# Attention and mixture-of-experts layer on one core: two of the four probability transposes move behind the output projection

**Profiler page.** The page is one execution under the profiler, slowest core; times in us unless marked ns, Lnnn a source line. Parts: engine busy times, 40 slices in busy tenths (PEclk is TensorE's granted clock), DMA queues, the critical chain, the costliest instruction groups (busy, mean ns, idle before and its releaser), DMA issues.

```text
span 1065.7 us, 19618 instructions
## 1 busy us (share of the span) xinstructions
PE 1014.2 (95%) x7006; PEld 934.0 (88%) x7006; DVE 754.8 (71%) x2119; ACT 663.3 (62%) x1415; POOL 395.2 (37%) x480
## 2 busy tenths in 40 slices
PE   7799999999999999999999899998999999999995
PEld 6689888888878898888888799997999999999884
DVE  6778766787776787667777654347645778788894
ACT  5877767777767776677777542333334566666683
POOL 2544454545364445444554400000370122322232
PEclk8999999999999999999999999999999999999998
DMA  9500000000000000000002106664573232232231
GB/s 285 141 2 16 2 15 16 11 6 16 15 2 16 15 17 1 16 16 1 17 11 80 36 31 225 228 228 155 195 251 82 42 60 41 42 59 41 35 46 20
DMA packets 51376, 67.44 MB, mean 63 GB/s; under 512 B 9168, under 2 KB 47056, under 8 KB 50128
## 3 DMA queue, kind: packets, MB, share of 16 engines
q1 hardware_dynamic: 44128, 56.74, 16.6%
q0 software_dynamic: 7152, 9.46, 5.6%
HBM read 42.79 MB, written 23.40 MB: 62 GB/s over the span
## 4 chain that ended last, share of the span: by engine, by line
PE 69%; issue 10%; DVE 10%; ACT 5%; POOL 5%; DVEq 0%; DMA 0%; POOLq 0%; ACTq 0%
PE scores L1440 6%; PE scores L1441 5%; PE scores L1442 5%; PE shared L1440 5%; PE shared L1442 5%; PE shared L1441 5%; PE flip L1523 5%; PE summed L1440 4%; PE summed L1441 4%; PE summed L1442 4%; PE mixed L1440 3%; PE mixed L1441 3%; PE mixed L1442 3%; PE flip L1440 3%; PE flip L1442 3%
## 5 line engine op out<-in xcount | busy, mean ns | idle before, releaser
L531 POOL TENSOR_TENSOR probs<-probs,rinv 128x256 f32<-128x256 f32 (+3 forms) x252 | 177.1, 734 | 175.9 <-DVE rinv L992 175.9
L968 DVE CUSTOM_DVE_ANT_0 probs<-scores,mask 128x256 f32<-128x256 f32 (+3 forms) x252 | 118.9, 489 | 74.6 <-issue 74.6
L659 ACT ACTIVATE probs<-probs,nbias,rq 128x256 f32<-128x256 f32 (+3 forms) x252 | 164.0, 652 | 0.0
L595 POOL DMA_INDIRECT out<-y,meta x39 | 66.4, 1704 | 191.8 <-DVE y L1279 187.0
L514 POOL TENSOR_TENSOR rq<-ssq,power 128x4 f32<-128x4 f32 x80 | 82.2, 1028 | 97.5 <-DVE ssq L977 97.5
L883 DVE TENSOR_TENSOR pT_lo<-flip,pT_hi 128x512 fp32r<-128x512 f32 x160 | 103.8, 681 | 20.3 <-ACT pT_hi L665 20.1
L883 DVE TENSOR_TENSOR ew_lo<-resident,ew_hi 128x1024 fp32r<-128x1024 f32 (+3 forms) x114 | 112.8, 991 | 1.0 <-ACT ew_hi L675 0.8
L665 ACT ACTIVATE pT_hi<-flip 128x512 fp32r<-128x512 f32 x160 | 88.8, 595 | 20.9 <-PE flip L1523 20.5
L675 ACT ACTIVATE ew_hi<-resident 128x1024 fp32r (+6 forms) x114 | 97.8, 873 | 4.9 <-PE shared L1442 2.5
L675 ACT ACTIVATE h_hi<-h 128x512 fp32r<-128x512 f32 (+1 forms) x96 | 53.7, 559 | 69.5 <-DVE h L1021 69.5
L1440 PE MATMUL scores<-kT_hi,qT_lo 128*128 128x128 f32 (+3 forms) x256 | 88.6, 346 | 8.1 <-DVE rowmax L968 5.1
(11 more groups left out here) (243 smaller groups left out, 3364.3 us busy)
## 6 DMA issues: line engine op xcount, KB each, us to landing
resident<-experts SPq DMA_DIRECT2D x9, 1920.0 KB, 8.5
slots_dram<-rows_out SPq DMA_DIRECT2D x2, 2120.0 KB, 18.7
xb<-x2n_dram SPq DMA_DIRECT2D x16, 256.0 KB, 7.1
out<-y SPq DMA_DIRECT2D x16, 256.0 KB, 2.2
xb<-slots_dram SPq DMA_DIRECT2D x16, 256.0 KB, 3.2
x_tok<-x SPq DMA_DIRECT2D x16, 128.0 KB, 2.5
probs<-Wq SPq DMA_DIRECT2D x8, 256.0 KB, 6.1
wo_raw<-Wo SPq DMA_DIRECT2D x4, 512.0 KB, 8.8
```

What stands on the lines that cost most here:

```text
L531: pool.tensor_tensor(row, row, scale, ALU.mult).then_inc(s_probs, 1)
L595: pool.indirect_dma_start(out=out, out_offset=bass.IndirectOffsetOnAxis(ap=meta[:, r, EXPERTS:META].bitcast(mybir.dt.int32), axis=0), in_= ...
L659: nc.scalar.activation(row, row, ACT.Exp, bias=nbias[:, u, h:h + 1], scale=rq[:, s % KV, h:h + 1], accum_out=rowsum[:, u, h:h + 1]).then_i ...
L968: nc.vector.tensor_tensor_reduce(out=probs_of(s, h), in0=scores[p % 2][:, 0:n_keys], in1=mask[:, SEQ - n_keys:SEQ], scale=1.0, scalar=-3.0 ...
```

**Starting point.**

- median of 3 runs: 1066.79 us (1065.37 to 1068.11)
- the profiled execution's own time: 1067.48 us
- its span in the profile: 1065.7 us
- TensorE busy (matmuls): 1014.2 us, 95% of the span
- VectorE busy: 754.8 us, 71%
- ScalarE busy: 663.3 us, 62%
- GpSimd busy: 395.2 us, 37%
- chain that ended last, by engine: PE 69%, issue 10%, DVE 10%, ACT 5%, POOL 5%

**Task.**

```python
x = x + attn(layernorm(x))     # 16 query heads, 4 key heads, head size 128
x = x + ffn(layernorm(x))      # 8 experts, top 2 of them, and 2 shared ones

q = rms_norm((x @ Wq).reshape(B, S, 16, 128), gq)
k = rms_norm((x @ Wk).reshape(B, S, 4, 128), gk)     # each repeated for 4 query heads
v = (x @ Wv).reshape(B, S, 4, 128)
attn = softmax(where(causal, q @ k.T * scale, -inf))
out = (attn @ v).reshape(B, S, 16 * 128) @ Wo
```

**Change tried.** In each step the flips of the third and fourth tile of keys are issued behind `project_out` (key heads 0 to 2) or behind the middle fill (key head 3), directly ahead of the late fill, if there is one, and the mixes. Only TensorE's order changes; it differs in the 30 steps of this loop in which the mixed tile has three or four tiles of keys. The programs of the other engines are unchanged.

```diff
                 elif t:
                     project_out(t - 1, g)
-                for j in range(2, keys):
-                    flip_tile(m, j)
                 if g == KV - 1:
                     for f in middle(s):
                         fill(f)
                 elif t:
                     project_out(t - 1, g)
+                for j in range(2, keys):
+                    flip_tile(m, j)
                 for f in late(s):
                     fill(f)
                 for j in range(keys):
                     mix(m, j)
```

**Forecast.** TensorE, busy 95% of the span, was taken to bound the attention steps. Gains of 4.6 and about 1.5 us, 6.1 us, less 2.8 us lost, made 3.3 us, of which 2.8 us was kept: 1064.0 us, range 1059.5 to 1069.0 us.

**After the run.** About level: a run takes 0.37% less time than it did.

| | before | after |
|---|---|---|
| median, 8 runs each | 1068.07 us | 1063.79 us |
| lowest to highest | 1065.37 to 1068.70 us | 1060.57 to 1066.08 us |
| span of the profiled execution | 1065.7 us | 1060.7 us |

The ratio is 0.9963, 95% interval 0.9949 to 0.9977: 0.37% faster, 4.3 us by the medians.

The account below looks back on a forecast made before the run.

Parts of the forecast that it names:

- the main gain: Key head 3: flips behind the projection end the third mix's wait; four steps gain 0.45 us, four 0.7 us: 4.6 us.
- the class of over 0.3%: Whole kernel: faster by over 0.3%, chance 0.43; within 0.3% had 0.40, slower 0.17.
- The wait for a bank: Flips waited 3.2 us in twelve waits for a bank; later flips find it free, about 1.5 us gained.
- The loss: Key heads 0 to 2: uncovered pT_lo latency costs 2 us in eight three-tile steps, ScalarE's later work 0.8 us: 2.8 us.
- ScalarE being late: Key heads 0 to 2: ScalarE's exp, copy and squares come later, 0.1 us in eight steps, 0.8 us lost.
- The strongest way to the other side: ScalarE and VectorE end steps about 0.8 us behind; scores wait for row maxima in most of 30 steps: about 1071 us.
- The 0.5 us held back: Of the 3.3 us net gain only 2.8 us was kept, as some waits would move rather than vanish.

**Why the prediction was right, point by point.**

The forecast was 1064.0 us, 2.8 us less than the 1066.8 us known then; the measured time was 1063.79 us, 4.3 us less than the 1068.07 us of the same comparison. The direction and the mechanism of the main gain held; some sizes were off. That the two times agree within 0.2 us is luck: the gain was put 1.5 us too small, and the median of the kernel before came out 1.3 us higher with eight runs than with three. The change of 0.37% is only just in the class of over 0.3%, which had a chance of 0.43; its interval, 0.23% to 0.51%, reaches into the next.

The terms used here: a step serves one tile of queries and one key head (0 to 3). In it TensorE transposes the probabilities, one "flip" for each of the one to four tiles of keys, into one of two PSUM banks; ScalarE copies a flip as `pT_hi`, VectorE makes `pT_lo` from it, and a "mix" of three matmuls uses both. A "fill" is a projection, or the transposes of one, for a later step, and ScalarE copies it too. The change issues the third and fourth flip later, directly ahead of the mixes or of a late fill in front of them. The lengths of steps were read from profiles, from the last mix matmul of one step to that of the next.

**The main cause: two engines with opposite orders in key head 3.** The prediction said that ScalarE copies the fill ahead of the flip, while TensorE issued the flip ahead of the fill, so that the third mix waits 0.7 us for a flip that has long been done. The timeline of the kernel before has it, in a step of key head 3 with three tiles:

```profile
260.34 0.60 PE L1523 MATMUL flip<-ident,probs 128*128 128x128 f32 x4
...
262.36 0.60 ACT L642 ACTIVATE q_tok<-shared 128x512 f32<-128x512 f32 x1 [2.43 <-PE shared L1442]
...
262.86 0.59 ACT L665 ACTIVATE pT_hi<-flip 128x512 fp32r<-128x512 f32 x1
...
263.48 0.69 DVE L883 TENSOR_TENSOR pT_lo<-flip,pT_hi 128x512 fp32r<-128x512 f32 x1 [1.28 <-ACT pT_hi L665]
```

The flip ended at 260.94 and its copy began at 262.86, behind that of the fill; the third mix could start only at 264.23, 0.93 us after the matmul before it. The cause was shown by leaving TensorE's order alone and letting ScalarE copy the flip first: 1059.74 us against 1066.97 us, with 0.82 us gone from each of the four three-tile steps of key head 3 and 0.81 us from its three four-tile steps that have a fill. The change reaches the same wait from the other side. Moving the flips behind the fill, in key head 3 alone, took 5.5 us off the time (1061.46 us). In its three-tile steps the change gets back only 0.46 of the 0.82 us, since the flip now comes late itself and the third mix still starts 0.47 us after the matmul before it, where 0.23 us is usual. The prediction had 0.45 us there. It counted four four-tile steps in key head 3; the last batch's has no fill, so no mismatch, and its length changed by 0.01 us. Its sum of 4.6 us for this wait stands against 1.83 + 3 x 0.81 = 4.3 us.

The Trainium skill, in "TensorE: Matmul & The Clock Gate", section "Architectural detail: the array is 16× 32×32, not 1× 128×128", calls the queues of ScalarE and VectorE strictly first in, first out. The trace agrees: the flip had lain ready for 1.42 us when ScalarE, which had been idle for 2.43 us, took the fill at 262.36 first.

**The wait for a bank was under-sized: 1.5 us was said, 2.6 us measured.** This is the term of the sum that was most off. With four tiles, the third and fourth flip wait until the first two have been read. One such step of key head 3, first in the kernel before, then in the kernel after:

```profile
304.31 0.42 PEld L1523 LDWEIGHTS flip<-ident,probs 128*128 128x128 f32 x4 [0.22 <-DVE pT_lo L883]
304.31 1.25 PE L1523 MATMUL flip<-ident,probs 128*128 128x128 f32 x8
304.91 0.42 PEld L1523 LDWEIGHTS flip<-ident,probs 128*128 128x128 f32 x4 [0.18 <-DVE pT_lo L883]
```

```profile
303.27 1.03 PE L1523 MATMUL flip<-ident,probs 128*128 128x128 f32 x8
```

In key head 0 the late flips gave 0.45 us in each of three steps, in the last step of key head 2 0.36 us, and in key head 3 0.30 us in three steps (1.11 us by the change less 0.81 us by ScalarE's order alone). The prediction took the weight loads' idle time in the list of waits, 3.2 us in twelve waits, and halved it without a reason. Those twelve waits lie in six steps, three of key head 0 and three of key head 3, and these gave back 2.25 us, seven tenths of it. The step of key head 2 is behind the 570 us at which the list ends.

**The loss was of the right size, but not by its own working.** The prediction said that with three tiles in key heads 0 to 2 two mixes don't cover the 1.35 us from a flip's end to `pT_lo`: 2 us in eight steps, and 0.8 us more from ScalarE being late. Its terms, 1.35 us less 1.4 us plus 0.2 us of overlap, make 0.15 us a step, and it wrote 0.25 us. The stall itself measured 0.18 us in key head 1 (0.41 us between starts, where 0.23 us is usual); a further 0.11 us came behind it, at the next matmul, which no term had. In steps, the measured loss was 0.30 us in key head 1, 0.14 us in key head 2, and in key head 0 0.08 us where a late fill lies in between and 0.32 us in the one step without it: 2.3 us in twelve steps. In key head 2 the third mix is as late as in key head 1, but it was 0.16 us late before the change already, when VectorE took the row maxima of the scores ahead of `pT_lo` (in one such step `pT_hi` was there at 252.21, and `pT_lo` began at 253.50). Putting the lone flip back ahead of the output projection in key heads 0 to 2 gave all of the 2.3 us back and brought 1059.72 us.

ScalarE's delay is real: in key head 1 its copy of the mixed values starts 0.86 us after the start of the last mix matmul, where it was 0.42 us. The 0.8 us put on it was not seen. The step after (four tiles, key head 2) is 0.06 us longer, 0.2 us in all, and even there no matmul is listed as waiting for ScalarE; whether its delay is the cause of the 0.06 us is not shown.

**The strongest way to the other side** was that the row maxima of the next step come late in most of the 30 steps that differ, for 1071 us. It did not happen: from 30 to 570 us the scores' weight loads waited 8.5 us for them, 8.6 us before.

**The 0.5 us held back** for waits that would move rather than vanish was not needed; the parts of the change added up. Late flips in key head 3 alone gave -5.3 us in the steps, late flips in the other heads alone +0.7 us, and both together, the change, -4.4 us. The measured time is a net of a gain of some 6.8 us and a loss of some 2.5 us, which no single wait in the list shows.

**What to carry to other kernels.**

Where two engines with fixed programs work on the same two items, compare the order in which one issues them with the order in which the next takes them: a result that lies done behind one that is not yet made is a wait that a faster copy does not remove, and either program can be turned round. Before moving an instruction for such a wait, count what lies between the producer and its reader afterwards: six matmuls of 0.23 us, the first of which started 0.25 us ahead of the flip's modelled end, did not cover a latency of 1.35 us; with the four transposes of a further flip there was next to nothing left to wait for. And a change that treats all steps alike can be a sum of gains and losses; measured by kind of step the two can be parted, and a form that leaves the losing steps as they were gained 6.8 us in the steps instead of 4.4 us (1059.72 us, 1063.79 us with the change). Turning ScalarE's order in key head 3 gained more there (5.7 us) than moving TensorE's flips (5.2 us); the two best parts, that and late flips in the four-tile steps of the other heads, were not run together.

**What the runs showed of the hardware that was not expected.**

A wait of TensorE costs more than the gap. In two steps of the kernel after, with three tiles of keys, the matmul behind the one that had waited came 0.34 us later (261.56 to 261.90, and 283.70 to 284.04), not 0.23 us: 0.11 us more, each time. So the wait of 0.70 us in key head 3 of the kernel before cost 0.81 us, which is what letting ScalarE copy the flip first gave back. It takes no wait to see something near it: behind the first matmul after a flip's transposes, the next came 0.32 us later (282.04 to 282.36). What makes this longer distance was not looked into. The 0.23 us between undisturbed 512-column matmuls was measured at a granted clock of 1.00 (2.4 GHz) from 30 to 570 us. The Trainium skill, in "TensorE: Matmul & The Clock Gate", section "Back-to-back issue gap", gives 518 cycles for the isolated gap of 512 columns, by estimate 0.216 us at 2.4 GHz; the trace is 0.01 us above it. For a stream of weight loads and matmuls the section gives about 131 ns with 512 columns. The trace does not agree: in such a stream they came 0.23 us apart.

The lengths of the steps were also steadier than the time of the kernel: a step that no edit touched agreed within about 0.05 us between kernels (apart from the second), and one step with its like in other batches, while whole runs of one kernel spread over up to 5.5 us. Reading a change step by step resolved 0.1 us, which no median here could.
